# Attention loop with two unit banks, fillers in quarters, and ScalarE's exponential taken ahead of its copies

**Profiler page.** How to read it: one execution, slowest core, us unless ns; L and a number is a source line. 1 busy time by engine, 2 the same in 40 slices (tenths; PEclk the granted TensorE clock), 3 DMA queues, 4 the chain that set the end, 5 groups by cost and what they waited for, 6 DMA issues and landing times.

```text
span 611.1 us, 11461 instructions
## 1 busy us (share of the span) xinstructions
PE 562.7 (92%) x4584; PEld 350.7 (57%) x4584; DVE 409.0 (67%) x863; ACT 335.0 (55%) x719; POOL 127.9 (21%) x158
## 2 busy tenths in 40 slices
PE   4879899999988998999999998999988999969997
PEld 4338555555536887655555565555555555568543
DVE  4667886877845576766667666677788874487325
ACT  3864765546544566566556565567668854515200
POOL 1520410676630001111111111111112220300000
PEclk9979989999999999999999999999999999989999
DMA  7996020020022363211020200204232103590000
GB/s 276 387 387 240 28 71 2 2 71 1 3 69 70 104 205 126 70 36 42 1 76 1 76 1 2 74 1 145 69 103 86 55 1 146 227 365 11 0 1 34
DMA packets 28211, 55.98 MB, mean 92 GB/s; under 512 B 2080, under 2 KB 5408, under 8 KB 28032
## 3 DMA queue, kind: packets, MB, share of 16 engines
q1 hardware_dynamic: 27584, 55.26, 26.4%
q10 hardware_dynamic: 576, 0.01, 0.0%
HBM read 53.95 MB, written 0.52 MB: 89 GB/s over the span
## 4 chain that ended last, share of the span: by engine, by line
PE 61%; DVE 21%; ACT 9%; DMA 4%; issue 2%; POOL 1%; SPq 1%; POOLq 0%; DVEq 0%
PE ps L1500 16%; PE ps L1502 15%; PE ps L1501 15%; PE ps L1783 3%; PE ps L1676 3%; DVE mem L1223 3%; DVE mem L1298 3%; DMA mem<-in_ctx 2%; ACT mem L888 2%; DVE mem L1327 2%; DVE mem L1036 2%; DVE mem L1393 2%; PE ps L1888 2%; DVE mem L1046 2%; ACT mem L911 1%
## 5 line engine op out<-in xcount | busy, mean ns | idle before, releaser
L1500 PE MATMUL ps<-mem 128*128 128x512 f16 (+4 forms) x880 | 273.9, 317 | 20.7 <-DVE mem L1330 9.1
L1501 PE MATMUL ps<-mem 128*128 128x512 f16 (+4 forms) x880 | 276.8, 316 | 0.0
L1502 PE MATMUL ps<-mem 128*128 128x512 f16 (+4 forms) x880 | 269.8, 316 | 0.0
L1500 PEld LDWEIGHTS ps<-mem 128*128 128x128 f16 (+1 forms) x880 | 86.4, 98 | 90.6 <-DVE mem L1330 22.6
L1502 PEld LDWEIGHTS ps<-mem 128*128 128x128 f16 (+1 forms) x880 | 86.4, 98 | 55.3
L1501 PEld LDWEIGHTS ps<-mem 128*128 128x128 f16 (+1 forms) x880 | 85.8, 98 | 49.4 <-issue 1.0
L626 POOL TENSOR_SCALAR mem<-mem 128x544 f32<-128x544 f32 x64 | 48.7, 761 | 275.5 <-DVE mem L1306 275.5
L888 ACT ACTIVATE mem<-ps,mem 128x544 f32<-128x544 f32 x64 | 45.7, 713 | 56.3 <-DVE mem L1301 56.1
L668 ACT ACTIVATE mem<-ps 128x512 f16<-128x512 f32 x64 | 38.1, 595 | 59.4 <-PE ps L1502 58.9
L1046 DVE SCALAR_TENSOR_TENSOR mem<-ps,mem 128x512 f16<-128x512 f32 x64 | 43.9, 686 | 36.0 <-ACT mem L668 35.9
L1327 DVE TENSOR_TENSOR mem<-ps,mem 128x512 f16<-128x512 f32 x64 | 44.2, 691 | 16.0 <-ACT mem L911 15.9
(11 more groups left out here) (175 smaller groups left out, 647.8 us busy)
## 6 DMA issues: line engine op xcount, KB each, us to landing
mem<-in_wo SPq DMA_DIRECT2D x9, 1024.0 KB, 5.3
mem<-in_ctxT SPq DMA_DIRECT2D x8, 1024.0 KB, 6.2
mem<-in_wq SPq DMA_DIRECT2D x8, 1024.0 KB, 5.3
mem<-in_ctx SPq DMA_DIRECT2D x7, 1024.0 KB, 14.9
mem<-in_ffn_gate SPq DMA_DIRECT2D x1, 2496.0 KB, 8.8
mem<-in_ffn_up SPq DMA_DIRECT2D x1, 2496.0 KB, 14.4
mem<-in_ffn_down SPq DMA_DIRECT2D x1, 2304.0 KB, 9.3
mem<-in_wq SPq DMA_DIRECT2D x1, 2048.0 KB, 15.9
```

The source lines that it names most:

```text
L1500: pe.matmul(dst, l_hi, r_hi, start=first, stop=False)
L1501: pe.matmul(dst, l_hi, r_lo, start=False, stop=False)
L1502: return pe.matmul(dst, l_lo, r_hi, start=False, stop=last)
```

**Starting point.**

| what | value |
|---|---|
| time, median of 3 runs | 612.37 us |
| the profiled execution's own time, and its span | 612.85 us, 611.1 us |
| granted TensorE clock, mean | 0.989 |
| TensorE, VectorE, ScalarE busy, whole span | 92%, 67%, 55% |
| small transpose of an item (line 1784), first and last start | 232.1 us, 508.6 us |
| VectorE's low half of a unit's copy (line 1046) | 686 ns, 64 times |
| ScalarE's copy of a unit (line 668) | 595 ns, 64 times |
| ScalarE's half of a weight split (line 660) | 623 ns, 68 times |
| 360 to 400 us: TensorE, VectorE, ScalarE busy | 37.57, 26.75, 24.14 us |
| 460 to 480 us: TensorE, VectorE, ScalarE busy | 17.96, 17.74, 15.74 us |
| load of the fifth sublayer's gate weight, issue to landing | 8.8 us |

**Reference program.**

```python
b, q_len, _ = latents.shape
kv_len = q_len + context.shape[1]
hidden_states = jnp.concatenate([context, latents], axis=1)
q = (latents @ Wq).reshape(b, q_len, N_KV_HEADS, N_GROUPS, HEAD_DIM)
k = (hidden_states @ Wk).reshape(b, kv_len, N_KV_HEADS, HEAD_DIM)
v = (hidden_states @ Wv).reshape(b, kv_len, N_KV_HEADS, HEAD_DIM)
scores = jnp.einsum('bqhgd,bkhd->bhgqk', q, k) * scale
attn = jax.nn.softmax(scores.astype(jnp.float32), axis=-1).astype(q.dtype)
out = jnp.einsum('bhgqk,bkhd->bqhgd', attn, v)
out = out.reshape(b, q_len, N_HEADS * HEAD_DIM)
return out @ Wo
...
approx_up = hidden_states @ up_w.T
gate_pre = hidden_states @ gate_w.T
ffn_out = jax.nn.silu(hidden_states @ ffn_gate_w.T) * (hidden_states @ ffn_up_w.T) @ ffn_down_w.T
```

**Change tried.** The transposes of the 512 context columns get a semaphore of their own, and the scores two items ahead follow them at once in every item; the transpose of the last 32 columns comes behind the scores, and it and PV use bank 7 alone (before: banks 6 and 7 in turn). Fillers come in steps of a quarter of a unit (or one head of the output product), 3.25 steps an item through the whole loop, and units use banks 5 and 6 in turn. ScalarE takes the exponential right behind the copies of the transposes, then a unit's copy, then splits and panels; VectorE takes the maximum ahead of the unit's low half in every item (before: only in odd ones). The splits of the output weights (32 chunks) run in items 33 to 62 (before: 34 to 58). In the fifth sublayer ScalarE and VectorE split the gate weight ahead of the first tile's tokens.

```diff
-UNITS0 = LATE_Q
-PANELS0 = UNITS0 + (B - RING) * SPAN
...
+USTEP0 = 4 * LATE_Q
+HSTEP0 = USTEP0 + 4 * (B - RING) * NITEM
+STEPS = HSTEP0 + NH
+SPLIT_AT = {2: (CSEQ[RING], 0, 2), 3: (CSEQ[RING], 2, 4),
+            **{10 * (b - RING) - 4 + 2 * k: (CSEQ[b], k, k + 1) for b in range(RING + 1, B) for k in range(4)}}
+PANEL_AT = dict(enumerate((33, 35, 37, 39, 41, 43, 45, 47, 50, 51, 52, 53, 53, 54, 54, 55,
+                           55, 56, 56, 57, 57, 58, 58, 59, 59, 60, 60, 60, 61, 61, 62, 62)))
+def first_step(n):
+    return 0 if n == 0 else min((13 * n + 6) // 4, STEPS)
...
 ScalarE, item(b, i):
+                act.wait_ge(pt_tail_ready, n + 1)
                 for part in (0, 2):
                     ins = act.activation(pT_hi[g % 2][part * S:(part + 1) * S, CT, cols],
-                                         ps[0:S, 6 + g % 2, 256 + r * P:256 + (r + 1) * P], ACT.Copy)
+                                         ps[0:S, 7, 256 + r * P:256 + (r + 1) * P], ACT.Copy)
                 ins.then_inc(pt_tail, 1)
+                if n + 2 < B * NITEM:
+                    exp_of(n + 2, r)
+                if filled_query(n) is not None:
+                    c, h = filled_query(n)
+                    query_half(c, h, fill_bank(h))
+                if filled_unit(n) is not None:
+                    unit_of(filled_unit(n), fill_bank(filled_unit(n)))
+                    if filled_unit(n) % NITEM == 2:
+                        latent_keys_hi(filled_unit(n) // NITEM)
                 if n in SPLIT_AT:
                     split_hi_of(SPLIT_AT[n][0], range(*SPLIT_AT[n][1:]))
-                if unit_done(n) is not None:
-                    unit_of(unit_done(n), 5)
                 for chunk in panel_chunks(n):
                     panel_hi(chunk)
-                if n + 2 < B * NITEM:
-                    exp_of(n + 2, r)
...
 VectorE, item(b, i):
-                if unit_done(n) is not None and not r:
-                    unit_of(unit_done(n), 5)
                 if more:
                     row_max(n + 2, r)
+                if filled_unit(n) is not None:
+                    unit_of(filled_unit(n), fill_bank(filled_unit(n)))
                 if n in SPLIT_AT:
                     split_lo_of(SPLIT_AT[n][0], range(*SPLIT_AT[n][1:]))
-                if unit_done(n) is not None and r:
-                    unit_of(unit_done(n), 5)
...
 TensorE, item(b, i):
-                if r == 0:
-                    pe.wait_ge(ot_lo, b * NKV + (g + 1))
                 for c in range(CT):
-                    pe.transpose(ps[:, 4, c * P:(c + 1) * P], prob[r][:, c * P:(c + 1) * P], ident)
+                    last = pe.transpose(ps[:, 4, c * P:(c + 1) * P], prob[r][:, c * P:(c + 1) * P], ident)
+                last.then_inc(pt_ready, 1)
+                score_ahead(n)
+                if r == 0 and n:
+                    pe.wait_ge(ot_lo, b * NKV + g)
+                pe.transpose(ps[0:S, 7, 256 + r * P:256 + (r + 1) * P], prob[r][:, CTX:KVL], ident)\
+                  .then_inc(pt_tail_ready, 1)
+                for step in steps_of(n):
+                    if step < USTEP0:
+                        fill_query(step)
+                    elif step < HSTEP0:
+                        fill_unit(step)
+                    else:
+                        fill_head(step)
                 if r:
                     pe.wait_ge(pt_lo, n + 2)
...
 fifth sublayer, ScalarE:
-            tokens_hi(4, 0)
             for i, (src, dst) in enumerate(((fg, fg_hi), (fu, fu_hi))):
                 act.wait_ge(w5_in[1 + i], 16)
                 for k in range(KT):
                     act.activation(dst[:, k], src[:, k], ACT.Copy, scale=WS).then_inc(w5_hi, 1)
+                if i == 0:
+                    tokens_hi(4, 0)
 fifth sublayer, VectorE:
+            ffn_lo(0, fg, fg_hi, fg_lo, range(1, KT))
             tokens5_lo(0)
-            ffn_lo(0, fg, fg_hi, fg_lo, range(1, KT))
             ffn_lo(1, fu, fu_hi, fu_lo, range(0, 1))
             add_wo(1)
+            ffn_lo(1, fu, fu_hi, fu_lo, range(1, 2))
             tokens5_lo(1)
-            ffn_lo(1, fu, fu_hi, fu_lo, range(1, KT))
+            ffn_lo(1, fu, fu_hi, fu_lo, range(2, KT))
```

More of the change, by code:

```diff
@@ L76 @@
 QSEQ = tuple(range(5, 13))
-SPAN = NITEM + 1
 LATE_Q = 4
-UNITS0 = LATE_Q
-PANELS0 = UNITS0 + (B - RING) * SPAN
[L81 to L84, removed]
+USTEP0 = 4 * LATE_Q
[7 more added lines that the diff above has]
+    return 0 if n == 0 else min((13 * n + 6) // 4, STEPS)
 SD, NG, THD, FF = 128, 6, 2.5, 1248
@@ L366, in program @@
         pt_tail = sem("pt_tail")
+        pt_tail_ready = sem("pt_tail_ready")
         pt_lo = sem("pt_lo")
@@ L406, in o0_dst, with steps_of, filled, filled_query @@
             return pairs.rearrange("p g (t i q) -> p g t i q", t=NT, i=P // S)[:, :, :, i, :]
[L408 to L424, removed]
+        def steps_of(n):
+            return range(first_step(n), first_step(n + 1))
+        def filled(n):
+            ended = [s for s in range(first_step(n - 1) + 2 if n else 0, first_step(n) + 2) if s % 4 == 3 and s < HSTEP0]
+            return ended[0] // 4 if ended else None
+        def filled_query(n):
+            j = filled(n)
+            return divmod(2 * (NPANEL - 2) + j, 2) if j is not None and j < LATE_Q else None
+        def filled_unit(n):
+            j = filled(n)
+            return EARLY + j - LATE_Q if j is not None and j >= LATE_Q else None
+        def fill_bank(index):
+            return 5 + index % 2
         def panel_chunks(n):
@@ L912, in item @@
                    .then_inc(pt_hi, 1)
+                act.wait_ge(pt_tail_ready, n + 1)
                 for part in (0, 2):
                     ins = act.activation(pT_hi[g % 2][part * S:(part + 1) * S, CT, cols],
-                                         ps[0:S, 6 + g % 2, 256 + r * P:256 + (r + 1) * P], ACT.Copy)
+                                         ps[0:S, 7, 256 + r * P:256 + (r + 1) * P], ACT.Copy)
                 ins.then_inc(pt_tail, 1)
+                if n + 2 < B * NITEM:
[7 more added lines that the diff above has]
+                        latent_keys_hi(filled_unit(n) // NITEM)
                 if n in SPLIT_AT:
                     split_hi_of(SPLIT_AT[n][0], range(*SPLIT_AT[n][1:]))
-                if n < LATE_Q:
-                    query_half(NPANEL - 2 + n // 2, n % 2, 5)
-                if unit_done(n) is not None:
-                    unit_of(unit_done(n), 5)
-                    if unit_done(n) % NITEM == 2:
-                        latent_keys_hi(unit_done(n) // NITEM)
                 for chunk in panel_chunks(n):
                     panel_hi(chunk)
-                if n + 2 < B * NITEM:
-                    exp_of(n + 2, r)
                 if r:
@@ L931, in item @@
                     act.activation(o_hi[:, g * GR:(g + 1) * GR, b * S:(b + 1) * S],
-                                   ps[:, 6 + g % 2, 0:256].rearrange("p (h q) -> p h q", h=GR),
+                                   ps[:, 7, 0:256].rearrange("p (h q) -> p h q", h=GR),
                                    ACT.Copy, scale=1.0 / PS).then_inc(ot_hi, 1)
@@ L1329, in item @@
                 dve.wait_ge(pt_tail, n + 1)
-                dve.tensor_tensor(pT_hi[g % 2][S:2 * S, CT, cols], ps[0:S, 6 + g % 2, 256 + r * P:256 + (r + 1) * P],
+                dve.tensor_tensor(pT_hi[g % 2][S:2 * S, CT, cols], ps[0:S, 7, 256 + r * P:256 + (r + 1) * P],
                                   pT_hi[g % 2][0:S, CT, cols], ALU.subtract).then_inc(pt_lo, 1)
[L1332 to L1335, removed]
-                if unit_done(n) is not None and not r:
-                    unit_of(unit_done(n), 5)
+                if filled_unit(n) is not None and filled_unit(n) % NITEM == 2:
+                    latent_keys_lo(filled_unit(n) // NITEM)
                 if more:
                     row_max(n + 2, r)
+                if filled_query(n) is not None:
+                    c, h = filled_query(n)
+                    query_half(c, h, fill_bank(h))
+                if filled_unit(n) is not None:
+                    unit_of(filled_unit(n), fill_bank(filled_unit(n)))
                 if n in SPLIT_AT:
                     split_lo_of(SPLIT_AT[n][0], range(*SPLIT_AT[n][1:]))
-                if n < LATE_Q and r:
-                    query_half(NPANEL - 2 + n // 2, n % 2, 5)
-                if unit_done(n) is not None and r:
-                    unit_of(unit_done(n), 5)
                 chunks = panel_chunks(n)
@@ L1504, in _ @@
             pe.sem_inc(pt_lo, 1)
-            pe.sem_inc(ot_lo, 2)
             pe.wait_ge(consts_in, 16)
@@ L1718, in _, with query_half @@
                 r.then_inc(lat_ready, 1)
-            def query_half(c, i, bank):
+            def query_half(c, i, bank, parts=range(4)):
                 u = half_of(QSEQ[c])
-                for a in range(2):
-                    for k in range(KT):
+                for part in parts:
+                    a = part // 2
```

(31 more changed lines are left out.)

**Outcome.** New time over old: 1.0197, so slower.

The changed kernel took 624.89 us (median of 4 runs, 623.51 to 626.75) against 612.82 us for the kernel before (611.93 to 614.07): ratio 1.0197, interval 1.0163 to 1.0232. It is 12 us slower, and outside the predicted range, whose end was 622.

What follows compares the result with a forecast made beforehand. VectorE, waiting for ScalarE's exponential and unit copy, was to keep the loop above TensorE's 262 us: 262 + 12 + 3 + 7 + 2 = 286 us, 8 slower. With 6.5 us gained behind it, 612.4 + 8 - 6.5 = 614 us, range 600 to 622.

Steps and rivals of the forecast that it cites:

- this cycle: In every loop item VectorE runs low half and maximum, waits for ScalarE's exponential, and only then for its unit copy.
- 4.1 us of TensorE work an item: Loop: evenly spread fillers give every item 4.1 us of TensorE work, about 262 us in all.
- 3 us more for the four items 50 to 53: Late in the loop: items 50 to 53 cost 3 us more.
- about 4.9 us an item for the nine items 54 to 62: Loop's end: VectorE idles until exponential and first chunk's high half are done; 7 us above TensorE's 4.1 an item.
- a gain behind the loop: Fifth sublayer: chain starts some 6 us earlier, the third moved split gives a little; 6.5 us less.
- forecast 8 us longer: Whole loop: 262 + 12 + 3 + 7 + 2 = 286 us, against 278 before.
- VectorE's round: Loop item: 1.02, 0.95, 0.7, 0.6, 0.65 and 0.17 us; 4.1 with a unit, 3.0 without.
- Items without a unit: Loop: VectorE needs 3.0 us in such an item, plus 0.34 where there is an output copy.
- the 2 us that it adds without saying for what: Loop: the last term, 2 us, of the sum to 286 us, given without explanation.
- the forecast's 4.08 us: Loop: VectorE's average item, 81% with a unit and half of them with an output copy; level with TensorE.
- The three classes: Whole kernel: chances 0.36 faster, 0.31 the same, 0.33 slower.
- The other side: Loop: drift is absorbed between items, loop near TensorE's 262 to 270 us, time about 598 us; faster given 0.36.

**Why the prediction was wrong.**

**The main cause.** In the new kernel ScalarE runs the exponential ahead of the unit's copy and of the high halves of splits and panels, and the exponential has to wait for VectorE's maximum. So ScalarE first idles for the maximum (1.3 to 2.2 us in an item), and then VectorE idles 1.36 to 1.39 us for the exponential and the piece behind it: 54.4 us ahead of units, 14.3 ahead of panel chunks and 2.8 ahead of splits. An item that has such a piece becomes a serial cycle of VectorE and ScalarE of 4.2 to 5.5 us, where TensorE has 4.1 us of work on average. With the exponential alone put back behind those copies the kernel took 590.7 us instead of 624.9, and the loop 257.5 us instead of 291.7. With the exponential last, the rest of the change makes the kernel 3.9% faster than the kernel before; the exponential's new place turned that into 2.0% slower. Of those 3.9%, 5.6 us are the fifth sublayer's new order; the runs don't tell how the loop's gain (275.7 to 257.5 us) divides between the two unit banks, the even fillers and VectorE's order.

**What held.** The forecast named this cycle as the reason why the engines would not keep up, and most pieces were right: 4.1 us of TensorE work an item (4.09 measured with the exponential last), 3 us more for the four items 50 to 53 (2.9 over 4.1 us an item), about 4.9 us an item for the nine items 54 to 62 (44.0 us in all, 4.89 each), and a gain behind the loop, because the gate weight no longer waits for the tokens (6.5 us forecast, 5.2 in the trace, 5.6 with that part alone in the kernel before). ScalarE could start on the weight 11.3 us after the last low half, after 4.89 us of waiting for it to land; the forecast had put that at some 10.4 us.

**What failed: a wait that was put at nothing.** The loop was forecast 8 us longer and became 16.0 us longer (275.7 to 291.7 us, from the first to the last low half of the transposes). The forecast added up VectorE's round: low half of the transposes, maximum, exponential, unit copy, its low half, reciprocal. It had no term for the small transpose. In the new kernel that transpose shares bank 7 with every output, so in most even items TensorE holds it back until VectorE, at the end of its late round, has read the previous output. Its copy is late then, and VectorE waits for it, 0.29 to 0.36 us in 23 of the 32 even items and 1.02 us once, in item 5, 8.7 us in all. With the small transpose alone moved to free columns of other banks, an even item with a unit and without a split or chunk took 3.94 to 3.96 us instead of 4.23 to 4.29, the loop 284.1 us instead of 291.7, which is 8.4 us longer than before, and the kernel 616.3 us instead of 624.9. So this one missing term is about as large as what the loop was underestimated by. It costs that much only because VectorE is late already: with the exponential last, moving the transpose brought the loop from 257.5 to 256.5 us.

**What came out partly by luck.** That the other terms then add up to the measured loop is in part chance, since errors offset each other. Items without a unit were entered at 3.0 us, 3.34 with an output copy; the eight among items 6 to 48 took 4.01 us on average, with four splits or chunks among them, about 5 us more than entered. In four of them the split or chunk takes the unit's place behind the exponential (1.39 us of idle time, 4.26 to 4.31 us an item), in three the copy of the output does (1.16 to 1.29 us, 3.72 to 3.85 us), and that copy had no term; only one has nothing there (3.63 us). This cycle had been counted in full only for the items with units and for those at the end of the loop. The six items 0 to 5 took 29.6 us where the sum has about 27, with the 2 us that it adds without saying for what. Against that, items with a unit were entered at 4.27 us on average (4.1, and 0.34 for an output in every second one), and with the small transpose moved those without a split or chunk took 3.95 and 4.28 us in turn, 4.12 on average. An average that comes out level with TensorE's work, as the forecast's 4.08 us did, hides such items.

**The chances.** The three classes were given about a third each. The range's upper end allowed only 8 us over the forecast sum, and the loop's missing 8.0 us alone take that up; the gain behind the loop, 1.3 us smaller than forecast, and a start of the loop 0.6 us later come on top. The other side, a loop near TensorE's own work and 598 us, wasn't wrong as to what TensorE can do, but it needs the exponential to stand last.

**What to carry to other kernels.**

Where two in-order engines hand work to each other, put what is ready ahead of what must wait for the other engine: here the copies of one engine fit under the other's reduction, and swapping them with the exponential cost 34 us of 591. A new order is to be walked through as a cycle, one engine's instruction after the other's, kind of item by kind of item, and with every wait for a shared buffer in it: here the bank that the small transpose shares with the output nearly doubled the loop's loss, from 8.4 to 16.0 us. The line at which the busiest engine waits (19.4 us at one small transpose) need not be the main cause: ask why the engine it waits for is late, and look for the same idle time in every round there.

**What the runs showed that was not expected.**

With the exponential last the loop ran at TensorE's own work: 4.05 us an item over items 6 to 33, and in the stretch from 320 to 360 us TensorE was busy in all 40.00 us, at a granted clock of 1.00, with VectorE busy 27.99 and ScalarE 26.69. In the kernel after it was 37.76 in the same stretch, also at a clock of 1.00, with VectorE at 26.00 and ScalarE at 23.67: all three engines are less busy, as they must be where two of them wait for each other. The clock has no part in the difference.

The two remedies overlap. Moving the small transpose is worth 8.6 us while the exponential stands early (624.9 to 616.3), and 2.0 us with the exponential last (590.7 to 588.7), where the intervals of the two ratios overlap.
